# Filler products in TensorE's first pauses, one transpose for the gates, fewer waits and new orders, in a two-layer convolution and mixture-of-experts kernel

**Profiler page.** The page is one execution under the profiler, slowest core; times in us unless marked ns, Lnnn a source line. Parts: engine busy times, 40 slices in busy tenths (PEclk is TensorE's granted clock), DMA queues, the critical chain, the costliest instruction groups (busy, mean ns, idle before and its releaser), DMA issues.

```text
span 242.1 us, 3864 instructions
## 1 busy us (share of the span) xinstructions
PE 209.0 (86%) x940; PEld 126.8 (52%) x940; DVE 185.6 (77%) x539; ACT 174.4 (72%) x407; POOL 129.9 (54%) x208
## 2 busy tenths in 40 slices
PE   0965727769998997999999999999999999999991
PEld 0755414544556563584655655656456646563540
DVE  4678798999989987699978999964794897334133
ACT  5678997889665555974469943789999997885540
POOL 7047794718859765342398350997371535616022
PEclk9999956799999999999999999999999999999999
DMA  1199900086910695920790005200006200070540
GB/s 38 20 235 190 170 0 3 10 166 111 201 43 0 142 204 118 202 42 5 162 187 4 0 0 132 46 3 1 0 0 139 39 0 5 16 181 0 106 113 22
DMA packets 18544, 18.50 MB, mean 76 GB/s; under 512 B 5350, under 2 KB 12284, under 8 KB 18524
## 3 DMA queue, kind: packets, MB, share of 16 engines
q1 hardware_dynamic: 18524, 18.28, 37.0%
HBM read 17.56 MB, written 0.72 MB: 76 GB/s over the span
## 4 chain that ended last, share of the span: by engine, by line
PE 53%; POOL 11%; DMA 10%; issue 10%; DVE 7%; ACT 7%; SPq 1%; POOLq 1%; ACTq 0%; DVEq 0%
PE SPARE L1424 15%; PE SPARE L1305 15%; PE SPARE L1306 13%; DMA gates_b<-gates_dram 8%; PE SPARE L1309 6%; POOL total L572 4%; POOL rstd_a L699 2%; PE SPARE L1359 2%; DMA gates_dram<-gates_t 1%; PE SPARE L1370 1%; SPq L640 1%; POOL parts_a L711 1%; DVE hidden L1219 1%; ACT lam_fh L892 1%; DVE stats_a L1071 1%
## 5 line engine op out<-in xcount | busy, mean ns | idle before, releaser
L1305 PE MATMUL SPARE<-tok_z,up_hi 128*128 128x512 f32 x192 | 82.1, 427 | 1.4 <-ACT silu_h L939 0.8
L1306 PE MATMUL SPARE<-tok_z,up_lo 128*128 128x512 f32 x192 | 75.9, 395 | 0.0
L572 POOL TENSOR_TENSOR total<-total,weighted 128x512 f32<-128x512 f32 x39 | 50.1, 1284 | 27.1 <-DVE weighted L1242 14.1
L1424 PE MATMUL SPARE<-hidden,down 128*64 128x512 f32 x256 | 61.0, 602 | 1.0 <-issue 0.9
L939 ACT ACTIVATE silu_h<-SPARE 128x512 f32<-128x512 f32 x64 | 37.7, 598 | 25.9 <-PE SPARE L1306 25.9
L1305 PEld LDWEIGHTS SPARE<-tok_z,up_hi 128*128 128x128 f32 x192 | 36.4, 189 | 25.5 <-issue 10.0
L1219 DVE TENSOR_TENSOR hidden<-silu_h,SPARE 128x512 f32<-128x512 f32 x64 | 42.4, 675 | 3.5 <-ACT silu_h L939 3.2
L1306 PEld LDWEIGHTS SPARE<-tok_z,up_lo 128*128 128x128 f32 x192 | 36.4, 190 | 5.6
L1424 PEld LDWEIGHTS SPARE<-hidden,down 128*64 128x64 f32 x256 | 16.6, 136 | 31.8 <-issue 27.0
L959 ACT ACTIVATE hidden<-SPARE,expert_bias 128x512 f32<-128x512 f32 x32 | 22.3, 696 | 5.7 <-PE SPARE L1306 5.6
L945 ACT ACTIVATE hidden<-SPARE,expert_bias 128x512 f32<-128x512 f32 x32 | 22.2, 693 | 3.5 <-PE SPARE L1424 3.3
(11 more groups left out here) (127 smaller groups left out, 364.8 us busy)
## 6 DMA issues: line engine op xcount, KB each, us to landing
gates_b<-gates_dram SPq DMA_DIRECT2D x6, 1024.0 KB, 10.0
gates_b<-gates_dram SPq DMA_DIRECT2D x8, 512.0 KB, 6.1
up_raw<-in_L_ffn_w_dram SPq DMA_DIRECT2D x4, 384.0 KB, 7.7
gates_b<-gates_dram SPq DMA_DIRECT2D x2, 768.0 KB, 11.4
up_raw<-in_L_ffn_W_dram SPq DMA_DIRECT2D x2, 512.0 KB, 6.4
up_raw<-in_L_ffn_w_dram SPq DMA_DIRECT2D x4, 128.0 KB, 3.7
down<-in_L_ffn_w_dram SPq DMA_DIRECT2D x1, 512.0 KB, 10.3
down<-in_L_ffn_W_dram SPq DMA_DIRECT2D x1, 512.0 KB, 4.9
```

Source lines behind the costliest of these rows:

```text
L572: nc_engine.tensor_tensor(t, t, weighted[:, q % WEIGHED_RING, :], ALU.add).then_inc(s_sum, 1)
L1305: nc.tensor.matmul(dst, hi, z, start=True, stop=False)
L1306: return nc.tensor.matmul(dst, lo, z, start=False, stop=True)
L1424: last = nc.tensor.matmul(spare("down", q)[k * D:(k + 1) * D, :], w, hidden[:, at, :], start=(j == 0), stop=(j == chunks - 1))
```

**Starting point.**

- time, median of 3 (us): 245.1 (244.24 to 245.98)
- the profiled execution's own time (us): 244.24
- its span (us): 242.1
- mean granted TensorE clock: 0.97
- TensorE busy: 209.0 us, 86%
- VectorE busy: 185.6 us, 77%
- ScalarE busy: 174.4 us, 72%
- GpSimd busy: 129.9 us, 54%

**Reference program.**

```python
def conv(x, in_w, in_b, out_w, out_b, gamma, beta):        # x is normalised
    inp, og, fg = split(x @ in_w + in_b, 3)
    inp, og, lam = silu(inp), sigmoid(og), sigmoid(fg)
    inp_o = einsum('...hd,...he->...hde', 1 - lam, inp)    # pairs of channels
    state = bidir_scan_over_H(inp_o, lam) + bidir_scan_over_W(inp_o, lam)
    out = einsum('...hde,...hd->...he', state, og)
    return layernorm(out, gamma, beta) @ out_w + out_b
def ffn0(t, gate_w, gate_b, w1, w2, w3):                   # 16 experts, hidden 128
    dispatch = top-2 of softmax(t @ gate_w + gate_b), renormalised
    return sum_e dispatch[e] * ((silu(t @ w1[e]) * (t @ w2[e])) @ w3[e])
def ffn1(t, Wg, bg, W1, b1, W2, b2):                       # 8 experts, hidden 256
    w = softmax of the top-2 of (t @ Wg + bg)
    return sum_e w[e] * (gelu(t @ W1[e] + b1[e]) @ W2[e] + b2[e])
x = x + conv(_ln_c(x), L0...); t = t + ffn0(_ln_t(t), L0...)
x = x + conv(_ln_c(x), L1...); t = t + ffn1(_ln_t(t), L1...)
```

**Patch.** Four things. Before 13 stages, TensorE makes a number of products of the unit matrix with itself (77 in all) in the bank of the stage that follows, which overwrites them. The gates of a unit are kept expert by expert, four tiles side by side, so that one transpose turns all four tiles to (expert, tile) rows of 128 tokens; the copy and the store take that shape, and the layout in DRAM stays. A wait is left out where the same engine has already waited for that or a later stage of the same other engine, and the waits that are left are put in another order. The orders of the stages of TensorE, VectorE, ScalarE and GpSimd, and the lists of banks, are new.

```diff
 ORDER = {
     "PE": (
-        "a_turn0 a_turn1 b_turn0 p_f0 p_i0 v_turn0 p_o0 p_f1 p_i1 p_o1 products0 a_turn2 heads0 p_f2 p_i2 p_o2 "
-        "a_turn3 heads1 p_f3 p_i3 p_o3 a_turn4 e_turn0 p_f4 p_i4 e_turn1 logits0 p_o4 up_a0 heads2 up_b0 up_a1 "
-        "up_b1 up_a2 up_b2 g_turn0 up_a3 up_b3 heads3 up_a4 up_b4 up_a5 up_b5 up_a6 up_b6 up_a7 up_b7 up_a8 down0 "
...
-        "up_a88 up_b88 up_a89 up_b89 down42 down43 up_a90 g_turn7 down44 x_turn6 up_b90 up_a91 up_b91 up_a92 "
-        "up_b92 up_a93 down45 up_b93 up_a94 up_b94 up_a95 up_b95 down46 down47 x_turn7 "),
+        "a_turn0 a_turn1 b_turn0 p_f0 p_i0 v_turn0 p_f1 p_i1 p_o0 p_o1 products0 heads0 a_turn2 p_f2 p_i2 p_o2 "
+        "heads1 a_turn3 p_f3 p_i3 p_o3 e_turn0 a_turn4 e_turn1 heads2 up_a0 up_b0 up_a1 p_f4 p_i4 logits0 p_o4 "
+        "up_b1 up_a2 heads3 g_turn0 up_b2 up_a3 up_b3 up_a4 up_b4 up_a5 up_b5 up_a6 up_b6 up_a7 up_b7 up_a8 down0 "
...
+        "up_a89 down42 down43 g_turn7 up_b89 up_a90 up_b90 up_a91 up_b91 up_a92 up_b92 x_turn6 up_a93 up_b93 "
+        "down44 down45 up_a94 up_b94 up_a95 up_b95 down46 down47 x_turn7 "),
...
+BUSY_BEFORE = (
+    "a_turn0:10 a_turn1:1 products0:7 heads0:23 p_f2:2 heads1:3 a_turn3:7 p_f3:4 e_turn0:1 a_turn4:8 e_turn1:10 "
+    "up_b1:10 down0:1 ")
+BUSY = {stages_of(name.split(":")[0])[0]: int(name.split(":")[1]) for name in BUSY_BEFORE.split()}
...
-        gates = sb("gates", [P, TILES, 16])
-        gates_t = sb("gates_t", [16, TOK])
+        gates = sb("gates", [P, 16 * TILES])
+        gates_t = sb("gates_t", [16 * TILES, P])
...
+        place_of = {stage: (engine, i) for engine, stages in order.items() for i, stage in enumerate(stages)}
+        def listener():
+            heard = {}
+
+            def unheard(kind, u):
...
+                engine, i = place_of[kind, u]
+                if heard.get(engine, -1) >= i:
+                    return False
+                heard[engine] = i
+                return True
+
+            return unheard
...
-                sp.dma_start(gates_dram[u, 0:e, :], gates_t[0:e, :]).then_inc(s_gsent[u % 2], 16)
+                sp.dma_start(gates_dram[u, 0:e, :].rearrange("e (t p) -> (e t) p", t=TILES),
+                             gates_t[0:e * TILES, :]).then_inc(s_gsent[u % 2], 16)
...
-                nc.gpsimd.tensor_tensor(gates[:, :, 0:e], pick[:, 0, :, 0:e], pick[:, 1, :, 0:e],
+                nc.gpsimd.tensor_tensor(gates[:, 0:e * TILES].rearrange("p (e t) -> p t e", t=TILES), pick[:, 0, :, 0:e], pick[:, 1, :, 0:e],
                                         ALU.add).then_inc(s_gates, 1)
...
             def gates_copy(u):
                 e = EXPERTS[layer(u)]
-                act.wait_ge(s_gateturn, u + 1)
                 if u:
                     act.wait_ge(s_gsent[(u - 1) % 2], 16 * ((u - 1) // 2 + 1))
-                nc.scalar.activation(gates_t[0:e, :], spare("g_turn", u)[0:e, :], ACT.Copy).then_inc(s_gatec, 1)
+                if unheard("g_turn", u):
+                    act.wait_ge(s_gateturn, u + 1)
+                nc.scalar.activation(gates_t[0:e * TILES, :], spare("g_turn", u)[0:e * TILES, 0:P], ACT.Copy).then_inc(s_gatec, 1)
...
             def hidden_product(n):
-                dve.wait_ge(s_silu_h, STEP_AT[n] + 1)
-                dve.wait_ge(s_upb, n + 1)
-                if frees_hidden(n) is not None:
-                    dve.wait_ge(s_dn, frees_hidden(n) + 1)
+                if unheard("up_b", n):
+                    dve.wait_ge(s_upb, n + 1)
+                if frees_hidden(n) is not None and unheard("down", first_of_group(frees_hidden(n))):
+                    dve.wait_ge(s_dn, last_of_group(frees_hidden(n)) + 1)
+                if unheard("act", n):
+                    dve.wait_ge(s_silu_h, STEP_AT[n] + 1)
...
+            def wait_spare(kind, u):
+
+                held = bank_after[kind, u]
+                if held and unheard(*held):
+                    wait_bank(pe, kind, u)
+
+            def keep_busy(kind, u):
+
+                wait_spare(kind, u)
+                for _ in range(BUSY[kind, u]):
+                    nc.tensor.matmul(spare(kind, u)[:, 0:P], ident[:, :], ident[:, :], start=True, stop=True)
...
             def turn_gates(u):
                 e = EXPERTS[layer(u)]
-                wait_bank(pe, "g_turn", u)
-                pe.wait_ge(s_gates, u + 1)
-                for t in range(TILES):
-                    last = turn(spare("g_turn", u)[0:e, t * P:(t + 1) * P], gates[:, t, 0:e])
-                last.then_inc(s_gateturn, 1)
+                if unheard("gates", u):
+                    pe.wait_ge(s_gates, u + 1)
+                wait_spare("g_turn", u)
+                turn(spare("g_turn", u)[0:e * TILES, 0:P], gates[:, 0:e * TILES]).then_inc(s_gateturn, 1)
...
             for kind, u in order["PE"]:
+                if (kind, u) in BUSY:
+                    keep_busy(kind, u)
```

More of the change, by code:

```diff
@@ L139, in first_of_group, with last_of_group @@
     return q - q % DOWN_GROUP[layer(PAIR_UNIT[q])]
+def last_of_group(q):
+    return first_of_group(q) + DOWN_GROUP[layer(PAIR_UNIT[q])] - 1
 def two_branches(c):
@@ L232 @@
     (
[3 rows of a table removed]
-    (
[3 rows of a table removed]
-    (
[4 rows of a table removed]
-    (
-        "p_f0 products0 p_o2 add_h3 add_h4 up_a14 up_b15 up_a18 up_b20 up_b22 up_b25 p_f5 p_o5 up_a32 up_b33 "
-        "up_a36 up_b36 x_turn1 up_a41 up_a43 p_i6 up_a58 up_b60 up_a63 down31 x_turn3 add_h7 p_o8 x_turn4 up_a78 "
-        "up_a80 up_b82 up_b85 up_b87 down42 x_turn6 down45 "),
-    (
[3 rows of a table removed]
-    (
[3 rows of a table removed]
-    (
-        "p_o0 a_turn2 add_h2 p_o4 up_b5 up_a8 up_b9 up_a12 up_b13 e_turn3 up_b18 up_b21 up_a24 up_a26 p_i5 up_a40 "
-        "up_b42 p_f6 up_a46 up_b48 up_a51 up_b52 up_a55 up_b56 up_a60 up_b62 up_b65 p_f7 down33 up_a71 up_a73 "
-        "add_h8 up_a81 up_b83 down41 g_turn7 up_a93 down46 "),
-    (
[3 rows of a table removed]
[4 rows of a table added]
+    (
[3 rows of a table added]
+    (
[4 rows of a table added]
+    (
[4 rows of a table added]
+    (
[3 rows of a table added]
+    (
[3 rows of a table added]
+    (
+        "p_f1 heads0 p_o3 p_i4 up_b14 up_a17 up_b19 up_a23 up_b25 p_f5 up_b28 up_b31 up_a33 up_a35 up_a37 down16 "
+        "up_a43 p_i6 up_a59 up_b61 up_a65 up_b67 g_turn5 up_b70 up_b72 up_a74 up_a76 down37 logits6 up_b83 "
+        "e_turn8 logits7 up_a90 up_b93 down47 "),
+    (
+        "p_i1 p_i3 up_b2 up_a5 up_b7 up_a10 up_b11 up_b13 up_a16 up_b17 up_a21 up_b23 down10 p_i5 up_a41 up_b43 "
+        "add_h6 down25 up_a61 up_a63 down30 p_f7 up_a68 up_a71 up_a73 up_b74 add_h8 up_b81 up_a84 up_b86 down42 "
+        "up_a91 down45 "),
 )
@@ L783, in _ @@
         def _(act):
+            unheard = listener()
             def copy(dst, src):
@@ L825, in normalise @@
                 k = c % 2
-                act.wait_ge(s_rstd[n], c + 1)
-                if c >= 2:
-                    parts_ready(act, n, c - 2)
+                if c >= 2 and unheard(n + "_turn", c - 2):
                     act.wait_ge(s_turn[n], c - 1)
+                if unheard(n + "_rstd", c):
+                    act.wait_ge(s_rstd[n], c + 1)
                 tile = chunk_rows(c)
@@ L838, in normalise, with free @@
                                      ACT.Copy).then_inc(s_high[n], 1)
-            def free(s, c):
-                if same_slots(c) is not None:
+            def free(kind, s, c):
+                if same_slots(c) is not None and unheard(kind, same_slots(c)):
                     act.wait_ge(s, same_slots(c) + 1)
             def conv_columns(c):
-                act.wait_ge(s_turn["a"], c + 1)
-                free(s_po, c)
+                if unheard("a_turn", c):
+                    act.wait_ge(s_turn["a"], c + 1)
+                free("p_o", s_po, c)
                 nc.scalar.activation(conv_z[:, places(c)], spare("a_turn", c)[:, 0:tokens(c)], ACT.Copy).then_inc(s_z["a"], 1)
@@ L851, in forget_tanh @@
                 l = layer(unit(c))
-                act.wait_ge(s_pf, c + 1)
-                act.wait_ge(s_columns, 1)
-                free(s_add_w, c)
-                for way in ("fw", "rw", "fh", "rh"):
-                    free(s_lam[way], c)
+                for way in ("rh", "fh", "rw", "fw"):
+                    free("lam_" + way, s_lam[way], c)
+                free("add_w", s_add_w, c)
+                if unheard("b_cols", 0):
+                    act.wait_ge(s_columns, 1)
+                if unheard("p_f", c):
+                    act.wait_ge(s_pf, c + 1)
                 nc.scalar.activation(tanh_f[:, places(c)], spare("p_f", c)[:, 0:tokens(c)], ACT.Tanh,
@@ L861, in input_value @@
                 l = layer(unit(c))
-                act.wait_ge(s_pi, c + 1)
+                if unheard("p_i", c):
+                    act.wait_ge(s_pi, c + 1)
                 bank = spare("p_i", c)[:, 0:tokens(c)]
@@ L875, in output_tanh @@
                 l = layer(unit(c))
-                act.wait_ge(s_po, c + 1)
```

(193 more changed lines are left out.)

**Estimate beforehand.** TensorE was taken to set the pace from 60 us, with the stream starting only after the prologue. Gains 2 + 1.5 + 1 + 0.5 = 5 us took 245.1 to 240.1, shaded to 240.5 us, range 236.5 to 244.8.

**Effect.** Run time went up by 1.9%.

| | before | changed |
|---|---|---|
| time, median (us) | 245.75 | 251.11 (248.64 to 256.19, 12 executions) |
| ratio to before | | 1.0186, 95% interval 1.0141 to 1.0231 |
| the profiled execution (us), its span (us) | 244.24, 242.1 | 250.58, 248.6 |
| mean granted clock | 0.97 | 0.97 |
| TensorE busy (us) | 209.0 | 222.4 |

The kernel became slower by 1.9%. Ratios are taken over undisturbed executions, so they can differ from the quotient of the medians.

What follows compares the result with a forecast made beforehand.

Steps and rivals of the forecast that it cites:

- The step that failed: After 60 us: left-out waits and the new order give 0.5 us, as TensorE idles only 4.5 us there.
- The other side that was named: Prologue: products at the lower clock, 0.5 us each, start the stream 4 us later; about 249 us; slower 0.11.
- the filling: Prologue, first 60 us: added products raise TensorE's clock; 2 to 2.5 us, minus 0.5 us for delayed work, summed as 2.
- the transposes: Gates on TensorE: one transpose for four saves about 0.25 us, eight times; 1.5 us on the busy part.
- the tail: Last unit's chain: a shorter gate copy and the earlier turn of those gates give about 1 us.

Runs made afterwards that it cites:

- the cured kernel: The changed kernel with the layer-1 weight load issued behind the first unit's gates and the four layer-1 roundings and splits later; 244.61 us, ratio 0.9895.

**Why the prediction was wrong.**

The forecast was 240.5 us, faster by 2%; measured were 251.1 us against 245.8 us, slower by 1.9% (interval 1.4 to 2.3%).

**The cause of the outcome** is the place of one transfer. The new orders put ScalarE's rounding and GpSimd's splitting of the last layer-0 expert weights later, so the splits ended at 53.7 us. SyncE issues the 1 MB load of the layer-1 weights only after them, and the 32 KB store of the first unit's gates stands behind it in SyncE's list. The load moved from 46.6 to 53.7 us, next to the store, which then took 6.35 us instead of 1.84. The gates came back late, VectorE started to weigh at 66.5 us instead of 61.8 (waiting 5.5 us, and 5.0 us again for the second part), the banks of the down-projections stayed full, and TensorE stood still. From 60 to 230 us it was busy 157.3 us instead of 165.5. Two runs show this from both sides: with the gates sent ahead of the load and the layer-1 roundings later, the changed kernel took 244.6 us, 0.9895 of before; and the kernel before with nothing added but a wait that holds this load until the gates are copied took 251.5 us, 1.0214 of before.

The pauses also brought TensorE's lower clock back. From 65 to 70 us the granted clock was 0.50, and eight down products at 67.3 us took 3.68 us instead of 1.94. In the changed kernel the wait for the second part of the gates (until 75.7 us) covers this. In the old orders with the held load, the products of the up-projections from 67.8 to 71.3 us started 0.43 us apart instead of 0.23, and they lie on the chain that ended last, so part of that loss is put down to the clock by that chain; how much wasn't separated.

**The step that failed** is the one that gave the new order of stages 0.5 us and looked only at TensorE. It reasoned that TensorE idles 4.5 us after 60 us, so an order can win or lose little there. Idle time bounds what an order can win, not what it can lose. The stages to read were ScalarE's rounding of layer-0 weight pairs 3 to 7, in the new list behind the first up-projection's activations, and on GpSimd the gates of unit 0 ahead of splits 4 to 7; SyncE's wait for all eight splits, in unchanged code, turns that into a later load.

**The other side that was named** was the wrong one. It had the fillers run at the lower clock and delay the heads. The 23 fillers before the first heads were put at 11.5 us there; they took 5.40 us at full clock, and TensorE then still waited 0.57 us for the input of the heads. One group did run slow, ten early in the feed-forward stream: 4.13 us at a granted clock of 0.56, where ten others took 2.40 us at full clock. But without any filler the kernel took 254.0 us, 1.0234 of before (interval 1.0160 to 1.0309), not less than with them.

**The prologue** came out near the forecast's figure, partly for another reason. The forecast priced the filling at 2 us, and the first up-projection started 2.3 us earlier, the seventeenth 2.5 us. But in the one trace without fillers, in the same new orders, the first started 1.0 us later than with them (39.91 against 38.87 us) and the seventeenth 0.5 us, so the new orders gave the greater part. The fillers numbered 87, not the 77 of the forecast. The granted clock from 30 to 40 us rose from 0.50 to 1.00 (0.67 in the new orders without fillers), the heads of chunk 2 fell from 2.04 to 1.16 us, and a filler took 0.23 to 0.24 us at full clock (46 records, two to a filler, in 5.40 us), where 0.25 was estimated. The Trainium skill, page "TensorE: Matmul & The Clock Gate", section "Part 1: The HAM clock gate (the "warmup" mystery)", names the two levels 1.2 and 2.4 GHz and says that the clock is set by how busy TensorE has recently been; the traces agree, with the granted clock at 1.00 from 30 to 40 us where the pauses are filled and at 0.67 in the same orders where they aren't. The slow group of ten, at 0.56, had a pause of 1.6 us right before it, and before that TensorE had been busy for 3.7 us at 1.00.

But the prologue's lead didn't last. With the late gates cured, the changed kernel led by 4.2 us at the seventeenth up-projection (53.56 against 57.76 us) and by nothing at the forty-first (82.03 against 82.04); from there on the difference swings between 4.0 us ahead and 4.5 us behind, with other products placed differently in between, and at the last it leads by 0.4 us. On that way VectorE waited 2.8 us for the second part of the first gates, and TensorE 2.9 us for that weighing. That these waits ate the whole lead is argued from the trace; no run took them away. In time, too, the cured kernel's 0.9895 of before (interval 0.9843 to 0.9948) isn't apart from the 0.9927 (0.9885 to 0.9968) that the transposes and waits give alone, so no gain of the fillers and new orders is shown.

**The gates and the waits** were counted at 1.5 us for the transposes, 0.5 us for waits and order, and 1 us for the tail. With the old orders and no fillers, the transposes and waits alone gave 0.9927 of before (interval 0.9885 to 0.9968), some 1.8 us of the 3. The mechanism held: the transpose holds TensorE for 0.03 us before the next product starts (49.98 to 50.01) instead of 0.35, the copy takes 0.26 us instead of 0.57, and the span left after the last up-projection shrank by 0.6 us (9.7 instead of 10.3 us), not 1.

**A second wait that added nothing**: ScalarE also stood still for 5.67 us until the late load landed. With only its layer-1 roundings moved out of the way the profiled execution took 250.6 us, as the changed kernel did. The gates held the same stretch anyway. That this wait would be harmless with the gates on time isn't shown, as the gates sent first with the roundings left in place wasn't run.

**What to carry to other kernels.**

When stages are reordered, follow also what the change doesn't touch: a transfer that an unchanged wait ties to the last of a group of stages moves with that stage, and everything behind it in the issuing engine's list moves too. A small transfer on the critical round trip should be issued before a big one or well after it; 1 MB issued 1.35 us ahead of a 32 KB store made it 4.5 us longer. Ask of a filler or a faster prologue what the next wait on the chain lets through: here a lead of 4.2 us at the seventeenth up-projection was 0.4 us at the last, with the late gates cured.

**What the hardware showed that was not expected.**

The same 32 KB store took 1.84 us when the 1 MB load had been issued 7.0 us ahead of it, 3.03 us at 5.1 us ahead, 6.35 us at 1.35 us ahead in the changed kernel, 6.24 us at 1.35 us ahead in the old orders, and 1.80 us when it was issued first. The shape of the store's source, 16 partitions or 64, made no such difference.
